# A new order of copies, scatters, zeroing and small TensorE pieces, and one VectorE instruction for each scalar product, in a graph message kernel on one core

## The chip, the cores and the metric

One NeuronCore of one Trainium2 chip runs the whole program. The metric is the device time in microseconds (us) of one execution. TensorE (PE) does matmuls, VectorE (DVE), ScalarE (ACT) and GpSimd (POOL) work on tiles in on-chip memory, and SyncE (SP) issues most of the transfers. Each engine runs its own list of instructions in order and waits at semaphores for the others.

## The reference

N = 50000 nodes with 160 numbers each (64 scalars x0, and 32 vectors x1 of 3 components), E = 25000 edges.

```python
xj0, xj1 = _split(node_features[col])                 # col = dst
m0, m1 = _tp(xj0, xj1, e0, e1, wm000, wm011, wm101, wm110)
d0, d1 = _lin(xj0, xj1, lm0, lm1)
msgs = _merge(m0 + d0, m1 + d1)
agg = jax.ops.segment_sum(msgs, row, num_segments=N)  # row = src
a0, a1 = _split(agg)
u0, u1 = _tp(x0, x1, a0, a1, wu000, wu011, wu101, wu110)   # all pairs: x0 * a0 and so on
ud0, ud1 = _lin(x0, x1, lu0, lu1)
return node_features + _merge(u0 + ud0, u1 + ud1)
...
x = _layernorm(x + gnn(x, ...), axis=-1)
```

The update `_tp` is bilinear in a node's own features and in its summed messages. So the kernel computes it for each edge, with that edge's message, and adds the results by source node. Nodes without edges keep only the linear part.

## The kernel before

The edges are cut into 49 tiles of 512 (`TILES`, `T`). A tile has three stages, spread over three rounds of `body`: the front (gather of both ends' rows by GpSimd, features, messages), the middle (the bilinear products), and the back (one 160-number row for each edge, duplicate rows merged, and four scatters that add 128 rows each to `acc` in memory). In the round of tile t every engine does the middle of tile t, mixed with the front of tile t+1 and the back of tile t-1. After the last tile a second phase, 49 blocks of 1024 nodes, adds `acc`, the linear part and the layer norm.

The middle has 8 steps s, two in each of four groups m = 0 to 3. VectorE's list for one m is fixed: `vectors(3m)`, `scalars(2m)`, `vectors(3m+1)`, `both_t(2m)`, `vectors(3m+2)`, `scalars(2m+1)`, `both_t(2m+1)`.

- `vectors(n)` (L774) multiplies what TensorE's `fill_p(n)` (L863) put into PSUM by message vectors in `RX`. The message vectors, made by the piece a1, are spread to all partitions by three transfers RX<-RX, for which the first one of a tile waits.
- `scalars(s)` (L760) multiplies four planes `PA` (copies of x0 rows, brought by SP's `copy_x0`, two transfers of 512 KB for a step) by the message's scalars a0. In steps 0, 1, 3 and 5 (`SHARED`) VectorE makes only planes 0 and 1, and GpSimd's `share` (L445) planes 2 and 3.
- `both_t(s)` (L783) multiplies six planes, filled by `fill_z(s)` (L870, L871).
- GpSimd's `add_components(m)` (L455, L457) adds three vector products to one, once `vectors(3m+2)` is done.
- TensorE contracts the products: `contract_a(s)` (L885), `sums(s)` (L907, L913) and, for the last group, `contract_b` (L894).

Between these, TensorE does 16 small pieces a round, at the points (m, point) that the table `AUX_AT` names: xt, sx0 to sx2, ft0 to ft4, xr, a1 and a0 for the front, and ul0, ul1, ud0, ud1 for the back. All but a0 use one spare PSUM bank, so each waits until ScalarE has emptied it from the piece ahead. sx0 (L946) waits for the semaphore `lx_done`, which GpSimd gives at the end of `rest_x` (L405, L409). ScalarE's copy for ul0 waits until all scatters of the tile before have landed, because it overwrites their source `UL`.

GpSimd's scatters (L436) must not overlap: each waits until the one before has landed, and blocks whatever stands behind it in GpSimd's list. The first scatter also waits until `acc` has been zeroed, by 49 transfers of 640 KB (`zero`, L602) that ScalarE issues, three after each piece of the prologue and the other 13 in the round of tile 0.

Of the kernel before, what the change touches and what calls it, by code (L numbers as in the profile page):

```python
# [25 lines left out]
SHARED = (0, 1, 3, 5)  # L26
NSH = len(SHARED)
# [28 lines left out]
def constants():  # L56
# [14 lines left out]
AUX_AT = {(0, 0): "xt", (0, 2): "sx0", (0, 3): "ul0",  # L71
# [46 lines left out]
def build(nc, x, xT, xQ, idx, srcT, attr, wm, w000, w110, wt, wl, c_sel, c_eyeb, c_eye, c_fold, c_place, c_sum,  # L118
# [4 lines left out]
    with ctx:  # L123
# [101 lines left out]
        pa_made, ps_made = sem("pa_made"), sem("ps_made")  # L225
# [22 lines left out]
        def share_after(t, s):  # L248

            return t * NSH + (SHARED.index(s) + 1)  # L250

# [4 lines left out]
        def a0_after(t):  # L256

            if isinstance(t, int) and t == 0:
                return FRONT.index("a0") + 1
            return t * NAUX + (2 * NFRONT - 2 * NAUX + ORDER.index("a0") + 1)  # L260

# [3 lines left out]
        def _(sp):  # L265
# [23 lines left out]
            def copy_x0(t, s, par):  # L289

                for h in range(2):
# [5 lines left out]
            def replicate(first, other, pos, name, done):  # L297

                sp.wait_ge(aux_evac, pos.after(name))
                for w in range(1, 4):  # L300
                    sp.dma_start(RX[32 * w:32 * w + 32, other, first:first + 3, :], RX[0:32, other, first:first + 3, :]
                                 ).then_inc(done, 16)

            def body(t, par, front):
# [17 lines left out]
            load_rows(0, first=True)  # L322
            pro = prologue_pos()
            keep_x0(-1, 1, pro)
# [6 lines left out]
            with sp.Fori(0, (TILES - 3) // 2) as i:  # L331
                body(2 * i + 1, 1, True)
                body(2 * i + 2, 0, True)
# [38 lines left out]
        def _(pool):  # L372
# [56 lines left out]
            def scatter(b, j, pos, first=False):  # L429
                pool.wait_ge(aux_evac, pos.after(f"ud{j // 2}"))  # L430
# [7 lines left out]

            def share(t, s, par):

                pool.wait_ge(pa_in[s % 4], pa_landed(t, s))
                if s == SHARED[0]:
                    pool.wait_ge(aux_evac, a0_after(t))
                half = PA[:, s % 4, 2:4, :]
                pool.tensor_tensor(half, RX[:, par, 0:1, :].to_broadcast((128, 2, T)), half, ALU.mult).then_inc(ps_made, 1)  # L445
# [22 lines left out]
            def body(t, par, back, front):  # L468
# [12 lines left out]
                if back:  # L481
                    scatter(b, 0, pos, first)
                share(t, 3, par)
# [4 lines left out]
                if back:  # L488
                    scatter(b, 1, pos)
                if gathers:  # L490
                    gather(1)
                share(t, 5, par)
                add_components(t, 2, fresh)
                if back:
                    scatter(b, 2, pos)
# [3 lines left out]
                if back:  # L499
                    scatter(b, 3, pos)  # L500
                mark_prior(t)
                add_components(t, 3, fresh)

# [11 lines left out]
            with pool.Fori(0, (TILES - 3) // 2) as i:  # L515
# [606 lines left out]
```

## Time and profile before

| | |
|---|---|
| median of 3 runs | 3425.78 us (3421.69 to 3441.05) |
| profiled execution, its own time | 3427.72 us |
| its span, first to last instruction | 3425.9 us |
| mean granted TensorE clock | 0.954 of full speed |
| busy: PE, DVE, POOL, ACT | 2890.2, 2843.0, 2477.9, 1123.4 us |
| transfers, whole program | 668.74 MB, mean 195 GB/s |

The busy figures are sums over the whole program: no engine is busy all the time, so what sets the time must be read from who waits for whom within a round. The span holds three parts: the prologue up to VectorE's first product, 49 rounds, and the node phase.

### The profile page before, as it was taken

To read this page: it belongs to the slowest core of one execution; us is meant where nothing else is said; L and a number is where in the kernel's file an instruction comes from. 1 tells how busy PE (TensorE), PEld (TensorE's weight loads), DVE (VectorE), ACT (ScalarE), POOL (GpSimd) and SP (SyncE) were. 2 spreads that over 40 slices of the span, in tenths; PEclk is the share of its full clock that TensorE was granted. 3 is DMA by queue.
4 is the path that set the end of the run, shared out by engine and by line. 5 is a ranking of instruction groups with operands and counts; after the bars stand their busy time and mean duration, and the time that the engine had idled before them with its cause. 6 is when DMAs were issued, how large, how long until landed. Compare 5 with 4: busy or idle time off the path is not lost.

```text
span 3425.9 us, 56340 instructions
## 1 busy us (share of the span) xinstructions
PE 2890.2 (84%) x19845; PEld 1086.8 (32%) x19845; DVE 2843.0 (83%) x2310; ACT 1123.4 (33%) x2757; POOL 2477.9 (72%) x1866
## 2 busy tenths in 40 slices
PE   1699898898988989989889898888998988995664
PEld 0233232332333323233233232332333333332664
DVE  0688888898888888889888898888898988985877
ACT  1233232333233323333233332332333323321667
POOL 2577787787787778778777887877887877873222
PEclk9799999999999999999999999999999999998777
DMA  9978878888787887788877888777788887887997
GB/s 294 306 176 175 183 168 174 179 180 189 162 183 170 181 186 169 171 187 178 186 165 172 190 178 176 171 172 174 174 179 187 178 185 166 183 183 241 343 348 246
DMA packets 191151, 668.74 MB, mean 195 GB/s; under 512 B 32896, under 2 KB 96384, under 8 KB 140800
## 3 DMA queue, kind: packets, MB, share of 16 engines
q1 hardware_dynamic: 111136, 555.73, 68.7%
q0 software_dynamic: 47040, 48.21, 8.1%
q10 hardware_dynamic: 32928, 64.23, 5.0%
q8 instruction: 23, 0.38, 0.0%
q14 instruction: 24, 0.20, 0.0%
HBM read 523.53 MB, written 86.70 MB: 178 GB/s over the span
## 4 chain that ended last, share of the span: by engine, by line
POOL 31%; issue 25%; PE 22%; DMA 15%; ACTq 3%; ACT 2%; DVE 1%; POOLq 1%; SPq 0%; DVEq 0%
DMA acc<-UL,sidx 14%; POOL arena L455 9%; POOL arena L445 7%; PE banks L885 6%; PE banks L907 5%; PE banks L870 4%; ACTq L602 3%; PE banks L966 3%; POOL prior L464 2%; POOL front L393 2%; POOL front L391 2%; POOL arena L457 2%; POOL acc L436 2%; POOL front L405 1%; POOL SX L409 1%
## 5 line engine op out<-in xcount | busy, mean ns | idle before, releaser
L783 DVE TENSOR_TENSOR arena<-banks,RX 128x3072 f32<-128x3072 f32 x392 | 1312.4, 3348 | 30.5 <-PE banks L871 30.5
L774 DVE TENSOR_TENSOR arena<-banks,RX 128x1024 f32<-128x1024 f32 x588 | 716.9, 1219 | 456.1 <-PE banks L863 382.1
L885 PE MATMUL banks<-arena,weights 128*32 128x512 f32 x6272 | 771.8, 611 | 0.0
L907 PE MATMUL banks<-arena,sum 128*32 128x512 f32 x4704 | 746.3, 594 | 27.8 <-POOL arena L457 25.5
L760 DVE TENSOR_TENSOR arena<-banks,arena 128x1024 f32<-128x1024 f32 (+1 forms) x392 | 684.6, 1747 | 0.0
L436 POOL DMA_INDIRECT acc<-UL,sidx x196 | 316.8, 1616 | 430.9 <-DMA acc<-UL,sidx 203.4
L913 PE MATMUL banks<-arena,weights 128*32 128x512 f32 x1176 | 554.9, 594 | 0.0
L455 POOL TENSOR_TENSOR arena<-arena 128x1024 f32<-128x1024 f32 x196 | 521.6, 2661 | 17.0 <-DVE arena L774 16.8
L445 POOL TENSOR_TENSOR arena<-RX,arena 128x1024 f32<-128x1024 f32 x196 | 493.2, 2527 | 0.7
L457 POOL TENSOR_TENSOR arena<-arena 128x1024 f32<-128x1024 f32 x196 | 465.4, 2375 | 15.4
L870 PE MATMUL banks<-RX,weights 64*128 64x512 f32 x784 | 460.6, 669 | 5.2 <-DVE arena L783 5.1
L871 PE MATMUL banks<-XT,weights 64*128 64x512 f32 x784 | 460.6, 669 | 0.0
L907 PEld LDWEIGHTS banks<-arena,sum 128*32 128x32 f32 x4704 | 192.5, 110 | 527.5 <-issue 526.0
L591 ACT ACTIVATE front<-banks 128x512 f32<-128x512 f32 (+1 forms) x245 | 146.1, 596 | 551.6 <-PE banks L951 496.6
L885 PEld LDWEIGHTS banks<-arena,weights 128*32 128x32 f32 x6272 | 166.0, 111 | 338.2 <-issue 327.3
L391 POOL DMA_INDIRECT front<-x_dram,icur x196 | 194.0, 990 | 106.2 <-issue 103.4
L591 ACT ACTIVATE UL<-banks 128x320 f32<-128x320 f32 x196 | 85.7, 437 | 555.5 <-PE banks L967 328.8
L863 PE MATMUL banks<-ST,sel 32*128 32x512 bf16 x1176 | 232.2, 392 | 2.9 <-DVE arena L774 1.5
L393 POOL DMA_INDIRECT front<-x_dram,icur x196 | 187.3, 956 | 60.8 <-issue 60.5
L951 PE MATMUL banks<-eye,front 128*128 128x128 f32 (+1 forms) x980 | 161.8, 289 | 59.4 <-ACT RX L597 39.8
L597 ACT ACTIVATE RX<-banks 32x512 f32<-32x512 f32 x294 | 172.9, 588 | 105.2 <-PE banks L961 70.6
L591 ACT ACTIVATE ST<-banks 128x512 bf16<-128x512 f32 x147 | 87.8, 597 | 300.9 <-PE banks L946 274.5
(92 smaller groups left out, 3105.2 us busy)
## 6 DMA issues: line engine op xcount, KB each, us to landing
arena<-xs SPq DMA_DIRECT2D x784, 512.0 KB, 6.4
RX<-RX SPq DMA_DIRECT2D x294, 192.0 KB
acc<-zeros ACTq DMA_DIRECT2D x49, 640.0 KB
arena<-acc SPq DMA_DIRECT2D x49, 640.0 KB, 6.9
out_dram<-arena ACTq DMA_DIRECT2D x49, 640.0 KB, 6.7
rows<-srcT_dram SPq DMA_DIRECT2D x49, 256.0 KB, 5.8
arena<-xT_dram SPq DMA_DIRECT2D x18, 512.0 KB, 6.8
front<-xT_dram SPq DMA_DIRECT2D x15, 512.0 KB, 7.4
```

The source lines that it names most:

```text
L436: pool.indirect_dma_start(acc, bass.IndirectOffsetOnAxis(ap=sidx[:, j:j + 1], axis=0), UL[:, j, :], None, compute_op=ALU.add).then_inc(sca ...
L445: pool.tensor_tensor(half, RX[:, par, 0:1, :].to_broadcast((128, 2, T)), half, ALU.mult).then_inc(ps_made, 1)
L455: pool.tensor_tensor(q, part[:, :, 0, :], part[:, :, 1, :], ALU.add).then_inc(q_half, 1)
L457: pool.tensor_tensor(q, q, part[:, :, 2, :], ALU.add).then_inc(q_made, 1)
L760: dve.tensor_tensor(PA[:, b, 0:n, :], a0_bank[:, :, 0:T].to_broadcast((128, n, T)), PA[:, b, 0:n, :], ALU.mult).then_inc(pa_made, 1)
L774: dve.tensor_tensor(out, p_banks[:, :, 0:T], by, ALU.mult).then_inc(p_made, 1)
L783: dve.tensor_tensor(ZZ[:, h, :, :].rearrange("p (n k) e -> p n k e", n=2), z_banks[:, :, 0:T].rearrange("p n (k e) -> p n k e", k=1) .to_b ...
L870: pe.matmul(z_banks[:, 0, 0:T], WT[0:64, s, :], RX[0:64, par, 0, :], start=True, stop=True)
L871: pe.matmul(z_banks[:, 1, 0:T], WT[64:128, s, :], XT[64:128, par, :], start=True, stop=True).then_inc(z_filled, 1)
L885: last = pe.matmul(acc0[32 * q:32 * q + 32, 0:T], W000[:, 4 * s + i, o:o + 32], PA[:, s % 4, i, :], start=(s == 0 and half == 0), stop=False)
L907: last = pe.matmul(acc1[32 * k:32 * k + 32, 0:T], sum4[:, 28 - 4 * s:60 - 4 * s], ZZ[:, s % 2, 3 * n + k, :], start=(s == 0 and n == 0), s ...
L913: last = pe.matmul((acc1, acc0)[n][96:128, 0:T], W110[:, c, 32 * n:32 * n + 32], QB[:, (c // 2) % 2, c % 2, :], start=(c == 0 and n == 0), ...
```

## The change

Five things change.

1. `SHARED` and `share` go. VectorE's `scalars(s)` always makes all four planes in one instruction.
2. GpSimd's list is put in a new order. Scatters 0, 1 and 2 of tile t-1 stand later in the round of tile t, and scatter 3 becomes the first thing in the round of tile t+1, ahead of `rest_x`. In the round of tile 1 all of them are later still.
3. `AUX_AT` gives most pieces another point. At the start of a round TensorE now does `contract_a` of the last step and `fill_p(1)` ahead of `fill_z(0)`; `sx0` stands ahead of `fill_p(2)`, and a0 behind `sums(6)`. For m = 1 to 3 `fill_p(3m+1)` stands ahead of the piece.
4. The zeroing goes from ScalarE's queue to SP's: 10 transfers at the start, 6 after the first copies, 16 in round 0 and 17 in round 1. In the prologue ScalarE scales the large weights after sx2 and issues the RX<-RX transfers.
5. In the loop SP issues the RX<-RX transfers between the two halves of a copy. ScalarE's duplicate count (`repeats(t, 2)`) goes from the end of a round to the start of the next.

```diff
-AUX_AT = {(0, 0): "xt", (0, 2): "sx0", (0, 3): "ul0",
-          (1, 0): "ul1", (1, 1): "ud0", (1, 2): "sx1", (1, 3): "ud1",
-          (2, 0): "sx2", (2, 1): "ft0", (2, 2): "xr", (2, 3): "ft1", (2, 4): "ft2",
-          (3, 0): "a1", (3, 1): "ft3", (3, 2): "ft4", (3, 3): "a0"}
+AUX_AT = {(0, 0): "xt", (0, 1): "sx0", (0, 3): "ul0", (0, 4): "ul1",
+          (1, 0): "ud0", (1, 1): "sx1", (1, 3): "ud1", (1, 4): "sx2",
+          (2, 0): "ft0", (2, 1): "xr", (2, 3): "ft1", (2, 4): "ft2",
+          (3, 0): "a1", (3, 1): "ft3", (3, 3): "ft4", (3, 4): "a0"}
...
@@ SP
-                        copy_x0(t + 1, s - 4, 1 - par)
+                        copy_x0(t + 1, s - 4, 1 - par, (0,))
                         if s == 4:
-                            replicate(1, 1 - par, pos, "xr", x1_in)
+                            replicate(sp, 1, 1 - par, pos, "xr", x1_in)
                         elif s == 5:
-                            replicate(4, 1 - par, pos, "a1", a1_in)
+                            replicate(sp, 4, 1 - par, pos, "a1", a1_in)
+                        copy_x0(t + 1, s - 4, 1 - par, (1,))
+                    for n in range(zeroed[s], zeroed[s + 1]) if zeroed else ():
+                        zero(n)
...
+            sp.wait_ge(zeros_made, 1)
+            for n in range(10):
+                zero(n)
             keep_x0(-1, 1, pro)
             sp.wait_ge(xs_in, 16)
             for s in range(4):
                 copy_x0(0, s, 0)
-            replicate(1, 0, pro, "xr", x1_in)
-            replicate(4, 0, pro, "a1", a1_in)
-            body(0, 0, True)
+            for n in range(10, 16):
+                zero(n)
+            body(0, 0, True, range(16, 34, 2))
+            body(1, 1, True, (32, 35, 38, 41, 45, 49, 49, 49, 49))
...
@@ GpSimd
+                if back and not first:
+                    scatter(t - 2, 3)
                 if front:
                     rest_x(f, 0)
                     rest_x(f, 1)
-                share(t, 0, par)
-                share(t, 1, par)
                 add_components(t, 0, fresh)
...
                 mark_prior(t)
                 add_components(t, 3, fresh)
+                if first:
+                    scatter(b, 2, pos)
...
@@ VectorE
-                    b, n = s % 4, 2 if s in SHARED else 4
+                    b, n = s % 4, 4
...
@@ TensorE
+                    u, v = (t, s - 1) if m else (t - 1, S - 1)
                     if m == 0 and back:
+                        contract_a(u, v)
+                        fill_p(t, 1, par, fresh)
                         pe.wait_ge(aux_evac, pos.before)
-                    fill_z(t, s, par, fresh)
+                        fill_z(t, s, par, fresh)
+                    else:
+                        fill_z(t, s, par, fresh)
+                        fill_p(t, 3 * m + 1, par, fresh)
                     pieces(m, 0)
-                    fill_p(t, 3 * m + 1, par, fresh)
```

Where the change moves instructions is plainest in the lists. GpSimd's list, from the front of a round to its first gathers (acc<-UL is a scatter, SX<-front the end of `rest_x`, arena<-RX a share, arena<-arena `add_components`, front<-x_dram a gather). Before:

```order
L405 TENSOR_TENSOR front<-front,SX 128x384
L409 TENSOR_TENSOR SX<-front,SX 128x48x8
L445 TENSOR_TENSOR arena<-RX,arena 128x1024 x2
L455 TENSOR_TENSOR arena<-arena 128x1024
L457 TENSOR_TENSOR arena<-arena 128x1024
L422 TENSOR_TENSOR front<-front,acur 128x4x4x64
...
L436 DMA acc<-UL,sidx 50176x160
L445 TENSOR_TENSOR arena<-RX,arena 128x1024
```

After (line numbers are those of the changed kernel, register and wait-only rows are left out in all these lists):

```order
L444 DMA acc<-UL,sidx 50176x160
L412 TENSOR_TENSOR front<-front,SX 128x384
L416 TENSOR_TENSOR SX<-front,SX 128x48x8
L455 TENSOR_TENSOR arena<-arena 128x1024
L457 TENSOR_TENSOR arena<-arena 128x1024
L429 TENSOR_TENSOR front<-front,acur 128x4x4x64
...
L455 TENSOR_TENSOR arena<-arena 128x1024
L457 TENSOR_TENSOR arena<-arena 128x1024
L386 COPY icur<-idx_all 128x8
L398 DMA front<-x_dram,icur 128x160
L400 DMA front<-x_dram,icur 128x160
L444 DMA acc<-UL,sidx 50176x160
```

The shares are gone, and the fourth scatter of the tile before last stands ahead of `rest_x`, where none stood; the first scatter of the last tile stands behind the first two gathers instead of right behind the features.

TensorE's list at the start of a round, from the last step's contraction to `fill_p(2)` (RX,weights and XT,weights are `fill_z(0)`, eye,front the piece xt, ST,sel a `fill_p`, the eight rows of arena,weights `contract_a`, arena,sum `sums`, the four of arena,weights `contract_b`, eyeb,SX the piece sx0). Before:

```order
L870 MATMUL banks<-RX,weights 128x512
L871 MATMUL banks<-XT,weights 128x512
L943 MATMUL banks<-eye,front 128x128 x4
L863 MATMUL banks<-ST,sel 128x512 x2
L885 MATMUL banks<-arena,weights 32x512 x8
L907 MATMUL banks<-arena,sum 32x512 x6
L894 MATMUL banks<-arena,weights 32x512 x4
L863 MATMUL banks<-ST,sel 128x512 x2
L946 MATMUL banks<-eyeb,SX 128x128 x4
```

After:

```order
L878 MATMUL banks<-arena,weights 32x512 x8
L858 MATMUL banks<-ST,sel 128x512 x2
L865 MATMUL banks<-RX,weights 128x512
L866 MATMUL banks<-XT,weights 128x512
L936 MATMUL banks<-eye,front 128x128 x4
L900 MATMUL banks<-arena,sum 32x512 x6
L887 MATMUL banks<-arena,weights 32x512 x4
L939 MATMUL banks<-eyeb,SX 128x128 x4
L858 MATMUL banks<-ST,sel 128x512 x2
```

The piece sx0, with its wait for `lx_done`, stood behind `fill_p(2)` and now stands ahead of it. `fill_z(0)` stands behind `fill_p(1)` now.

ScalarE's list in the prologue, before from ft0 to xr (acc<-zeros is the zeroing, weights<-weights the scaling):

```order
L591 ACTIVATE front<-banks 128x512 [waits aux_ready]
L602 DMA acc<-zeros 512x1x320 x3
L597 ACTIVATE RX<-banks 32x512 [waits aux_ready]
L597 ACTIVATE RX<-banks 32x512 x2
L602 DMA acc<-zeros 512x1x320 x3
```

After, from sx0 to xr:

```order
L592 ACTIVATE ST<-banks 128x512 [waits aux_ready] x3
L552 ACTIVATE weights<-weights 128x1024 [waits weights_in]
L552 ACTIVATE weights<-weights 128x2048
L552 ACTIVATE weights<-weights 128x512
L552 ACTIVATE WL<-WL 64x128 x2
L552 ACTIVATE WL<-WL 128x128
L592 ACTIVATE front<-banks 128x512 [waits aux_ready]
L598 ACTIVATE RX<-banks 32x512 [waits aux_ready]
L598 ACTIVATE RX<-banks 32x512 x2
L260 DMA RX<-RX 32x1536 [waits aux_evac]
L260 DMA RX<-RX 32x1536 x2
```

No zeroing stands between the pieces any more; the scaling and the RX<-RX issues do.

## Rows read from the trace of the kernel before

**Rows 1.** The page: chain that ended last, then the costliest groups (line, engine, tiles, count, busy us, mean ns, idle before).

```profile
POOL 31%; issue 25%; PE 22%; DMA 15%; ACTq 3%; ACT 2%; DVE 1%; POOLq 1%; SPq 0%; DVEq 0%
...
L774 DVE TENSOR_TENSOR arena<-banks,RX 128x1024 f32<-128x1024 f32 x588 | 716.9, 1219 | 456.1 <-PE banks L863 382.1
...
L436 POOL DMA_INDIRECT acc<-UL,sidx x196 | 316.8, 1616 | 430.9 <-DMA acc<-UL,sidx 203.4
...
L445 POOL TENSOR_TENSOR arena<-RX,arena 128x1024 f32<-128x1024 f32 x196 | 493.2, 2527 | 0.7
...
L863 PE MATMUL banks<-ST,sel 32*128 32x512 bf16 x1176 | 232.2, 392 | 2.9 <-DVE arena L774 1.5
```

**Rows 2.** Timeline of VectorE from 1500 us: start us, us, instruction, idle before it.

```profile
1527.82 1.23 DVE L774 TENSOR_TENSOR arena<-banks,RX 128x1024 f32<-128x1024 f32 x1 [1.27 <-DMA RX<-RX]
...
1536.62 1.22 DVE L774 TENSOR_TENSOR arena<-banks,RX 128x1024 f32<-128x1024 f32 x1 [0.83 <-PE banks L863]
...
1552.48 1.22 DVE L760 TENSOR_TENSOR arena<-banks,arena 128x1024 f32<-128x1024 f32 x1
1553.61 3.35 DVE L783 TENSOR_TENSOR arena<-banks,RX 128x3072 f32<-128x3072 f32 x1
1556.88 1.22 DVE L774 TENSOR_TENSOR arena<-banks,RX 128x1024 f32<-128x1024 f32 x1
1558.01 2.28 DVE L760 TENSOR_TENSOR arena<-banks,arena 128x2048 f32<-128x2048 f32 x1
1560.20 1.21 DVE L774 TENSOR_TENSOR arena<-banks,RX 128x1024 f32<-128x1024 f32 x1
```

**Rows 3.** Timeline of GpSimd from 1500 us, one tile's round.

```profile
1505.46 1.63 POOL L436 DMA_INDIRECT acc<-UL,sidx  x1 [0.30 <-issue]
...
1512.01 2.38 POOL L455 TENSOR_TENSOR arena<-arena 128x1024 f32<-128x1024 f32 x1
...
1517.01 1.63 POOL L436 DMA_INDIRECT acc<-UL,sidx  x1 [0.17 <-issue]
...
1527.43 1.62 POOL L436 DMA_INDIRECT acc<-UL,sidx  x1 [3.73 <-DMA acc<-UL,sidx]
1528.49 1.85 POOL L464 TENSOR_TENSOR prior<-same,earlier 128x512 f32<-128x512 f32 x1
...
1535.09 0.92 POOL L405 TENSOR_TENSOR front<-front,SX 128x384 f32<-128x384 f32 x1
...
1552.36 1.60 POOL L436 DMA_INDIRECT acc<-UL,sidx  x1 [1.94 <-ACT UL L591]
```

**Rows 4.** Timeline of TensorE in the same tile, the piece sx0.

```profile
1537.68 0.40 PE L946 MATMUL banks<-eyeb,SX 128*128 128x128 bf16 x4 [1.11 <-POOL SX L409]
```

**Rows 5.** Timeline of VectorE: first vector product of tiles 2 and 48.

```profile
226.30 1.23 DVE L774 TENSOR_TENSOR arena<-banks,RX 128x1024 f32<-128x1024 f32 x1 [1.63 <-DMA RX<-RX]
...
3068.18 1.23 DVE L774 TENSOR_TENSOR arena<-banks,RX 128x1024 f32<-128x1024 f32 x1 [1.74 <-DMA RX<-RX]
```

**Rows 6.** Chain of waits, scatters only: start us, us until the scatter landed.

```profile
277.44 11.11 DMA acc<-UL,sidx
...
3147.44 6.47 DMA acc<-UL,sidx
...
3154.78 3.36 DMA acc<-UL,sidx
```

**Rows 7.** Start of the program: ScalarE's queue, then VectorE's first product, then two stretches by engine.

```profile
31.98 24.82 ACTq L602 DMA_DIRECT2D acc<-zeros  x3
...
101.16 1.23 DVE L774 TENSOR_TENSOR arena<-banks,RX 128x1024 f32<-128x1024 f32 x1 [98.84 <-PE banks L863]
...
60.00:80.00 20.00, 3.34 (x13) 1.64 (x14) 0.00 (x0) 2.96 (x5) 0.00 (x0) 1.00 1.05 379
120.00:140.00 20.00, 10.89 (x82) 3.12 (x78) 12.65 (x7) 1.43 (x3) 15.22 (x12) 0.79 1.04 302
```

**Rows 8.** All transfers of the first 180 us.

```profile
DMA packets 32094, 53.12 MB, mean 295 GB/s; under 512 B 2556, under 2 KB 28796, under 8 KB 30424
```

More of the change, by code:

```diff
@@ L260, in a0_after, with replicate @@
             return t * NAUX + (2 * NFRONT - 2 * NAUX + ORDER.index("a0") + 1)
+        def replicate(engine, first, other, pos, name, done):
+            engine.wait_ge(aux_evac, pos.after(name))
+            for w in range(1, 4):
+                engine.dma_start(RX[32 * w:32 * w + 32, other, first:first + 3, :], RX[0:32, other, first:first + 3, :]
+                                 ).then_inc(done, 16)
         block = ctx.enter_context(nc.Block())
@@ L287, in keep_x0, with copy_x0 @@
                 sp.dma_start(xs[F0 * (1 - par):F0 * (1 - par) + F0, :], XT[64:128, 1 - par, :]).then_inc(xs_in, 16)
-            def copy_x0(t, s, par):
-                for h in range(2):
+            def copy_x0(t, s, par, halves=(0, 1)):
+                for h in halves:
                     u = F0 * par + 8 * s + 4 * h
@@ L295, in copy_x0, with zero, body @@
                                  ).then_inc(pa_in[s % 4], 16)
[L297 to L304, printed above, removed]
+            def zero(n):
+                sp.dma_start(acc[n * TN:(n + 1) * TN, :].rearrange("(p a r) c -> p a (r c)", p=P, r=2),
+                             zeros[:, :, :].to_broadcast((P, JN // 2, 2 * C))).then_inc(acc_zeroed, 16)
+            def body(t, par, front, zeroed=None):
                 pos = body_pos(t, not (isinstance(t, int) and t == 0), front)
@@ L427, in features, with scatter @@
                                    a4[:, :, 0:3, :].to_broadcast((P, J, 3, F1)), ALU.mult).then_inc(feat_pool, 1)
-            def scatter(b, j, pos, first=False):
-                pool.wait_ge(aux_evac, pos.after(f"ud{j // 2}"))
+            def scatter(b, j, pos=None, first=False):
+                if pos:
+                    pool.wait_ge(aux_evac, pos.after(f"ud{j // 2}"))
                 pool.wait_ge(sidx_made, b + 1)
@@ L487, in body @@
                     gather(0)
-                if back:
-                    scatter(b, 1, pos)
+                if back and not first:
+                    scatter(b, 0, pos)
                 if gathers:
                     gather(1)
-                share(t, 5, par)
                 add_components(t, 2, fresh)
                 if back:
-                    scatter(b, 2, pos)
+                    scatter(b, 0 if first else 1, pos, first)
                 if gathers:
@@ L499, in body @@
                 if back:
-                    scatter(b, 3, pos)
+                    scatter(b, 1 if first else 2, pos)
                 mark_prior(t)
                 add_components(t, 3, fresh)
+                if first:
+                    scatter(b, 2, pos)
             gather_start(0)
@@ L669, in body @@
                 first = isinstance(t, int) and t == 1
-                zeroing = isinstance(t, int) and t == 0
                 if front:
@@ L689, in body @@
                             repeats(t, 1)
-                        if (m, point) == (3, 3):
-                            repeats(t, 2)
-                        if zeroing and m < 2:
-                            for n in range(5 * m + point, NT - 3 * NFRONT, 10):
-                                zero(3 * NFRONT + n)
             act.wait_ge(tables_in, 32)
@@ L717, in _ @@
             tail = tail_pos()
+            repeats(TILES - 1, 2)
             acc_out(TILES - 1)
```

62 lines of the change are left out of this document (26 added, 36 removed).

## The prediction

> **What bounds the kernel now.** I read the page first, then one round in the timelines of VectorE, GpSimd and TensorE, then the chain of waits, then the start. In the page the reader is to see that no engine is busy all the time, and that the chain that ended last runs 31% through GpSimd and 15% through transfers, but only 1% through VectorE [rows 1]. VectorE's `vectors` instructions stood idle 456.1 us, 382.1 of them for a `fill_p`, and GpSimd's scatters 430.9 us, 203.4 for the scatter before [rows 1].
>
> The mean round is (3068.18 - 226.30) / 46 = 61.78 us [rows 5]. The timeline of GpSimd shows what makes it: second to third scatter 11.55 us without a wait for a landing, third to fourth 10.42 with 3.73 idle for the landing, fourth to the next first 24.93 with 1.94 idle [rows 3]; the rest is the leg from the first to the second. GpSimd is never far ahead, and the others wait for it: sx0 on TensorE waits 1.11 us for the end of `rest_x` [rows 4], and VectorE the same tile's `vectors(2)` 0.83 us behind it [rows 2].
>
> VectorE alone needs less. From start to start, `vectors` takes 1.13 us (1556.88 to 1558.01), two planes of `scalars` 1.13, four planes 2.19, `both_t` 3.27 [rows 2]. A round is 12 x 1.13 + 8 x 3.27 + 4 x 1.13 + 4 x 2.19 = 53.0 us, 8.8 less than it lasts.
>
> **The change, part by part.** *Scalar products.* VectorE gets 4 x (2.19 - 1.13) = 4.2 us a round more: 57.2. GpSimd loses four shares of 2.53 us [rows 1], 10.1 us. The four-plane form runs today, so there is no unknown here. A share is on the bound, the VectorE time is covered by idle time up to 8.8 us: this part alone gives, if nothing else holds.
>
> *TensorE's order.* `fill_p(3m+1)` ahead of the piece, and pieces no longer side by side in the one spare bank, take away reasons for VectorE's waits; no matmul is added. I cost it at nothing itself: it decides only whether a round can come down to VectorE's 57.2. Near the start of a round one small wait is new: a0 stands behind `sums(6)`, so its copy, for which `scalars(0)` waits, ends some 0.6 us late (an estimate from TensorE's list). VectorE's floor is then 57.2 + 0.7 = 57.9.
>
> *Scatters.* This is the dear part. The fourth scatter now heads GpSimd's round, and waits for the third. Queued behind it is `rest_x`, for which sx0 waits, and sx0 now stands ahead of `fill_p(2)`, for which VectorE's `vectors(2)` waits. That closes a ring through a round:
>
> - `vectors(2)` to the end of `vectors(8)`: two groups of 3 x 1.13 + 2 x 3.27 + 2 x 2.19 = 14.3, and 1.2: 29.8 us [rows 2].
> - `add_components(2)` to the second scatter: 1512.01 to 1517.01, 5.0, and 0.1 to begin: 5.1 [rows 3].
> - Second scatter to third, L1, and third to fourth, L2. Between them GpSimd has two gather pairs or `mark_prior` and `add_components(3)`, some 7 to 8 us, so landings decide.
> - Fourth scatter to the start of `rest_x` like that to the one behind it today, 1527.43 to 1528.49: 1.06 [rows 3].
> - `rest_x` to sx0: 1535.09 to 1537.68, 2.59 [rows 3, 4].
> - sx0 (0.40) and `fill_p(2)` (0.392): 0.8 [rows 1, 4].
>
> Sum: 39.4 us + L1 + L2. What is L? The trace shows it from both sides. In the quiet tail a scatter landed after 3.36 us, beside the node phase's loads after 6.47; among copies and RX<-RX transfers after 11.11 [rows 6]. The next scatter starts 0.8 behind a landing. The third scatter of today stood among such traffic, and took 10.42 to the next [rows 3]. By the list of SP the second scatter of the new order goes out some 2 us behind a copy and three RX<-RX, and 5 us ahead of the next such batch: I take nearly the slow end, 11.1. The third goes out when that batch ends and a plain copy of 1 MB begins: between 6.47 + 0.8 = 7.3 and 11.9 I take 8.7. Round: 39.4 + 11.1 + 8.7 = 59.2 us, and the bounds are 57.9 (VectorE's floor) and 39.4 + 2 x 11.9 = 63.2.
>
> The Trainium skill, DMA: Bandwidth & Descriptors, "Queues, rings and completion order", says that each DMA engine takes turns between the queues that have work, a packet at a time. That speaks for the pace of a scatter being set by what SP has queued beside it, as 3.36 against 11.11 us show; a flat price of 10.42 would make the round 60.2.
>
> Against today's 61.8 this is -2.6 us for each of the 46 rounds from tile 2 to tile 47: -121 us.
>
> *The start.* VectorE's first product began at 101.16 us; one issue of three zeroing transfers held ScalarE's queue for 24.82 us [rows 7]. With nothing between the pieces ScalarE needs from 31.98 on some 10 to 15 us, less what the scaling moves; VectorE starts near 46, 55 us earlier. But the bytes stay. 53.12 MB moved in the first 180 us [rows 8], all zeroing among them. The last zeroing transfer now stands behind the first half of round 1, with some 6 MB more ahead of it: 59 MB. At 302 to 379 GB/s [rows 7] that is 156 to 195 us; I take 188, as copies and zeroing mixed ran at 302. Only then may the first scatter go. Behind it GpSimd needs some 10 + 11 + 9 us to the fourth and 4.5 to `vectors(2)`, which lies 10.5 behind a round's start: round 2 starts at 212 instead of 226.30 [rows 5], 15 us earlier. Bounds: -45 and -5.
>
> The Trainium skill, same page, "Issuing engines are not separate DMA queues", says that transfers of any issuing engine share the same DMA engines, so that another issuer saves issue time only. By ScalarE's queue alone the start would be worth -55, by the rule no more than the bytes allow; the transfer share of 1.05 and 1.04 in both stretches [rows 7] agrees with the rule.
>
> *The end.* The last round has VectorE's 4.2 us more, and one more scatter than before is still out when it ends, 6.47 + 0.8 = 7.3 us [rows 6], in part beside the last contractions: +8. The node phase isn't touched.
>
> Duplicate count, and halves of a copy around RX<-RX: RX<-RX goes out one 512 KB half earlier, which covers today's wait of 1.27 us at a round's first product [rows 2]. That wait lies in the ring's slack, so I give nothing for it.
>
> **Sum.** 3425.9 - 121 - 15 + 8 = 3298 us. The profiled execution took 3427.72 and the runs' median is 3425.78, 0.1 us from the span; I predict 3298 for the median.
>
> **The rivals.**
> - *VectorE becomes the bound.* If both scatters of the ring land in 8 us or less, L1 + L2 < 18.5 and the ring is shorter than VectorE's work: 57.9 a round, 46 x -3.9 = -179, and 3240 us. For it: 6.47 beside loads. Against it: the scatters beside a round's own traffic took 11.11 to land, or 10.42 to the next one [rows 3, 6].
> - *The scatter ring is slower than today's (the other side).* The place is the fourth scatter ahead of `rest_x` and sx0. It decides when L1 + L2 passes 22.4 us. With both at 11.9 the round is 63.2 or, with the wait for `ul0` behind the fourth scatter's landing, a little more: 46 x +1.5 = +69, and 3487 us. For it: 11.11 us is a landing of today's rounds, and three scatters in a row now depend on such landings where one did. Against it: the third goes out beside plain copies.
> - *The change doesn't do what it says:* what GpSimd gives up is taken back by the landings, L1 + L2 near 22.4, and only start and end count: within 0.5% of 3425.9 - 7 = 3419 us.
> - *The start gives nearly all.* Zeroing done by 156 us: 30 us more than I take, 3268 us.
>
> **How the numbers follow.** Chances: 0.54 for 3298 (own range 3262 to 3373, L1 + L2 from 19.0 to 21.4), 0.20 for 3240, 0.12 for 3487, 0.06 for no change, 0.08 for the start alone giving more (3268). A measurement of this kernel tells about 0.5%, 17 us, from no change. Faster is the first, second and last: 0.82; same 0.06; slower 0.12. The range takes in VectorE's floor with a good start (3240 - 25) and reaches up to 3420, so it leaves out the slower case and a little of the rest: 3215 to 3420.
>
> **What would show it.** Right: a mean VectorE pitch of 59 us from tile 2 on; `scalars` as 392 instructions of one form, 2.28 us; GpSimd idle ahead of the second, third and fourth scatter for landings; sx0 waiting for `rest_x` by 2 us or more, and `vectors(2)` idle behind it; first product near 46 us but round 2 near 212. Wrong: `vectors(2)` without a wait (VectorE's floor), a wait for copies `PA` (the transfers), or landings of 11 us three times in a row.

## The result, and the profile of the changed kernel

The changed kernel takes 3312.7 us (median of 4 runs, 3288.23 to 3323.59) against 3433.41 for the kernel before on the same chip. The ratio is 0.9641, 95% interval 0.9577 to 0.9705: 3.6% faster. 3298 was forecast. The profiled execution has a span of 3309.0 us against 3425.9.

The page of the changed kernel: the chain that ended last, then groups with busy time, mean and idle time ahead of them.

```profile
DVE 32%; issue 25%; DMA 23%; POOL 10%; PE 8%; SPq 1%; ACT 1%; POOLq 0%; DVEq 0%; ACTq 0%
...
L755 DVE TENSOR_TENSOR arena<-banks,arena 128x2048 f32<-128x2048 f32 x392 | 894.3, 2281 | 1.1 <-ACT RX L592 0.8
L769 DVE TENSOR_TENSOR arena<-banks,RX 128x1024 f32<-128x1024 f32 x588 | 715.6, 1217 | 185.3 <-DMA RX<-RX 115.3
...
L455 POOL TENSOR_TENSOR arena<-arena 128x1024 f32<-128x1024 f32 x196 | 492.9, 2515 | 520.2 <-DVE arena L769 520.2
...
L444 POOL DMA_INDIRECT acc<-UL,sidx x196 | 316.6, 1615 | 311.4 <-DMA acc<-UL,sidx 145.5
```

VectorE's vector products (L769, L774 before) idle 185.3 us where they idled 456.1 [rows 1], and the wait for a `fill_p` is no longer the chief one. In the chain that ended last GpSimd's share fell from 31% to 10%, VectorE's rose from 1% to 32% and that of transfers from 15% to 23%, 21% of it landings of scatters. GpSimd now has 520 us of idle time ahead of `add_components`.

One round, GpSimd first (`rest_x` is L412 and L416), then the product of TensorE's sx0 and the `fill_p(2)` behind it (L858), then VectorE's first, third (`vectors(2)`) and ninth (`vectors(8)`) vector products:

```profile
1508.71 1.62 POOL L444 DMA_INDIRECT acc<-UL,sidx  x1
...
1518.01 1.62 POOL L444 DMA_INDIRECT acc<-UL,sidx  x1 [2.63 <-DVE arena L769]
...
1527.43 1.61 POOL L444 DMA_INDIRECT acc<-UL,sidx  x1 [1.72 <-DMA acc<-UL,sidx]
1528.49 1.51 POOL L412 TENSOR_TENSOR front<-front,SX 128x384 f32<-128x384 f32 x1
1530.63 0.91 POOL L416 TENSOR_TENSOR SX<-front,SX 128x384 bf16<-128x384 f32 x1 [0.63 <-ACT SX L581]
...
1556.78 1.62 POOL L444 DMA_INDIRECT acc<-UL,sidx  x1 [0.31 <-issue]
...
1567.45 1.62 POOL L444 DMA_INDIRECT acc<-UL,sidx  x1 [0.17 <-issue]
...
1577.19 1.63 POOL L444 DMA_INDIRECT acc<-UL,sidx  x1 [3.06 <-DVE arena L769]
...
1586.54 1.61 POOL L444 DMA_INDIRECT acc<-UL,sidx  x1 [1.62 <-DMA acc<-UL,sidx]
```

```profile
1531.67 0.40 PE L939 MATMUL banks<-eyeb,SX 128*128 128x128 bf16 x4 [0.82 <-POOL SX L416]
1531.99 0.39 PE L858 MATMUL banks<-ST,sel 32*128 32x512 bf16 x2
```

```profile
1524.14 1.23 DVE L769 TENSOR_TENSOR arena<-banks,RX 128x1024 f32<-128x1024 f32 x1 [0.79 <-DMA RX<-RX]
...
1532.43 1.23 DVE L769 TENSOR_TENSOR arena<-banks,RX 128x1024 f32<-128x1024 f32 x1 [0.47 <-PE banks L858]
...
1561.07 1.22 DVE L769 TENSOR_TENSOR arena<-banks,RX 128x1024 f32<-128x1024 f32 x1
```

The ring that the prediction drew stands here link by link. The second scatter goes out at 1567.45, the third 9.74 us later, the fourth 9.35 after that. In the round before, from the fourth to `rest_x` 1.06, to sx0 3.18, to `vectors(2)` 0.76. From there to the end of `vectors(8)` (1562.29) 29.86, and 5.16 to the second scatter. Sum: 59.11 us. The releaser DVE that is named ahead of the third scatter isn't one: in the kernel a scatter waits for no product, and the last thing that it waits for is the landing of the scatter before it. The chain of waits of the changed kernel shows what ended the wait: start, us, what.

```profile
1508.71 8.48 DMA acc<-UL,sidx
1518.01 8.62 DMA acc<-UL,sidx
1527.43 1.61 POOL acc L444
```

These two scatters take 8.5 and 8.6 us to land, and the next starts 0.8 later.

The start: VectorE's first product of tiles 0, 2, 3 and 48 and `vectors(2)` of tile 2 (222.06), and GpSimd's first scatter.

```profile
53.04 1.23 DVE L769 TENSOR_TENSOR arena<-banks,RX 128x1024 f32<-128x1024 f32 x1 [50.72 <-DMA RX<-RX]
...
194.60 1.22 DVE L769 TENSOR_TENSOR arena<-banks,RX 128x1024 f32<-128x1024 f32 x1 [18.82 <-DMA RX<-RX]
...
222.06 1.23 DVE L769 TENSOR_TENSOR arena<-banks,RX 128x1024 f32<-128x1024 f32 x1 [19.65 <-PE banks L858]
...
274.82 1.23 DVE L769 TENSOR_TENSOR arena<-banks,RX 128x1024 f32<-128x1024 f32 x1 [2.15 <-DMA RX<-RX]
...
2948.80 1.22 DVE L769 TENSOR_TENSOR arena<-banks,RX 128x1024 f32<-128x1024 f32 x1
```

```profile
190.32 1.62 POOL L444 DMA_INDIRECT acc<-UL,sidx  x1 [29.38 <-DMA acc<-zeros]
```

The kernel before, first product of tile 3:

```profile
289.05 1.23 DVE L774 TENSOR_TENSOR arena<-banks,RX 128x1024 f32<-128x1024 f32 x1 [2.06 <-DMA RX<-RX]
```

Tile 3 begins at 274.82 where it began at 289.05, and tile 48 at 2948.80 where it began at 3068.18 [rows 5]. So the difference of the spans, -116.9 us, is -14.2 up to tile 3, 45 rounds of 59.42 for 61.76, -105.1, and an end of 360.2 for 357.7, +2.5.

### The profile page after: what moved, and what is told of

It reads as the page before. It is cut to its first block, busy times and chain, and to the rows that moved or that the text cites. A ratio compares the mean times of both kernels' runs of the same rounds, so it can differ in the third digit from the quotient of the medians.

```text
span 3309.0 us, 55874 instructions
## 1 busy us (share of the span) xinstructions
PE 2840.4 (86%) x19845; PEld 1083.5 (33%) x19845; DVE 3027.6 (91%) x2310; ACT 1117.3 (34%) x2757; POOL 2027.1 (61%) x1670
## 4 chain that ended last, share of the span: by engine, by line
DVE 32%; issue 25%; DMA 23%; POOL 10%; PE 8%; SPq 1%; ACT 1%; POOLq 0%; DVEq 0%; ACTq 0%
DMA acc<-UL,sidx 21%; DVE arena L778 17%; DVE arena L769 11%; DVE arena L755 4%; POOL arena L455 3%; POOL acc L444 2%; PE banks L878 2%; PE banks L900 1%; PE banks L865 1%; POOL front L412 1%; POOL SX L416 1%; PE banks L858 1%; DMA RX<-RX 1%; SPq L300 1%; PE banks L939 1%
## 5 line engine op out<-in xcount | busy, mean ns | idle before, releaser
L755 DVE TENSOR_TENSOR arena<-banks,arena 128x2048 f32<-128x2048 f32 x392 | 894.3, 2281 | 1.1 <-ACT RX L592 0.8
L769 DVE TENSOR_TENSOR arena<-banks,RX 128x1024 f32<-128x1024 f32 x588 | 715.6, 1217 | 185.3 <-DMA RX<-RX 115.3
L455 POOL TENSOR_TENSOR arena<-arena 128x1024 f32<-128x1024 f32 x196 | 492.9, 2515 | 520.2 <-DVE arena L769 520.2
L878 PE MATMUL banks<-arena,weights 128*32 128x512 f32 x6272 | 810.0, 609 | 0.0
L865 PE MATMUL banks<-RX,weights 64*128 64x512 f32 x784 | 451.5, 656 | 198.6 <-DVE arena L778 198.6
L906 PE MATMUL banks<-arena,weights 128*32 128x512 f32 x1176 | 552.6, 592 | 0.0
L457 POOL TENSOR_TENSOR arena<-arena 128x1024 f32<-128x1024 f32 x196 | 467.1, 2383 | 15.4
L866 PE MATMUL banks<-XT,weights 64*128 64x512 f32 x784 | 451.5, 656 | 0.0
L878 PEld LDWEIGHTS banks<-arena,weights 128*32 128x32 f32 x6272 | 177.7, 111 | 373.8 <-issue 373.8
L858 PE MATMUL banks<-ST,sel 32*128 32x512 bf16 x1176 | 233.1, 393 | 30.7 <-DVE arena L769 29.3
L400 POOL DMA_INDIRECT front<-x_dram,icur x196 | 188.1, 960 | 59.7 <-issue 59.4
L865 PEld LDWEIGHTS banks<-RX,weights 64*128 64x128 f32 x784 | 117.7, 188 | 290.5 <-DVE arena L778 262.5
L729 ACT ACTIVATE arena<-arena 128x160 f32<-128x160 f32 x392 | 166.6, 507 | 23.2 <-POOL arena L541 22.6
```

The source lines that it names most:

```text
L455: pool.tensor_tensor(q, part[:, :, 0, :], part[:, :, 1, :], ALU.add).then_inc(q_half, 1)
L457: pool.tensor_tensor(q, q, part[:, :, 2, :], ALU.add).then_inc(q_made, 1)
L755: dve.tensor_tensor(PA[:, b, 0:n, :], a0_bank[:, :, 0:T].to_broadcast((128, n, T)), PA[:, b, 0:n, :], ALU.mult).then_inc(pa_made, 1)
L769: dve.tensor_tensor(out, p_banks[:, :, 0:T], by, ALU.mult).then_inc(p_made, 1)
L865: pe.matmul(z_banks[:, 0, 0:T], WT[0:64, s, :], RX[0:64, par, 0, :], start=True, stop=True)
L866: pe.matmul(z_banks[:, 1, 0:T], WT[64:128, s, :], XT[64:128, par, :], start=True, stop=True).then_inc(z_filled, 1)
```

## The experiments

For each kernel: its ratio to the kernel before, and from its profile the mean round (first product of tile 8 to that of tile 44, over 36), then means over the rounds from tile 3 to tile 46: the time from the fourth scatter to the next first, from second to third and from third to fourth, and VectorE's idle time in a round. Each ratio is to the kernel before as it ran beside that kernel.

| kernel | ratio [95%] | round | 4th-1st | 2nd-3rd | 3rd-4th | idle |
|---|---|---|---|---|---|---|
| kernel before | 1 | 61.63 | 26.11 | 11.56 | 11.35 | 8.06 |
| changed kernel | 0.9641 [0.9577, 0.9705] | 59.45 | 29.49 | 9.57 | 9.53 | 1.97 |
| the same again | 0.9695 [0.9657, 0.9733] | 59.84 | 29.66 | 9.77 | 9.68 | 2.46 |
| `rest_x` first | 0.9472 [0.9445, 0.9499] | 58.32 | 25.65 | 9.72 | 12.21 | 0.99 |
| RX<-RX first | 0.9465 [0.9423, 0.9507] | 58.00 | 29.83 | 8.77 | 8.62 | 0.65 |
| both | 0.9439 [0.9411, 0.9466] | 58.07 | 25.52 | 8.83 | 13.04 | 0.77 |
| shares back | 0.9556 [0.9506, 0.9606] | 58.68 | 29.85 | 7.44 | 10.25 | 5.84 |
| 3/8 of copies out | 0.9394 [0.9360, 0.9428] | 57.97 | 31.85 | 7.36 | 7.99 | 0.60 |
| both, shares 1, 3 | 0.9211 [0.9187, 0.9235] | 56.39 | 24.93 | 8.83 | 12.93 | 1.07 |
| RX first, shares 1, 3 | 0.9231 [0.9210, 0.9252] | 56.40 | 29.25 | 8.80 | 8.66 | 1.14 |
| both, shares 0, 1, 3, 5 | 0.9152 [0.9129, 0.9174] | 55.90 | 25.47 | 7.10 | 11.69 | 2.42 |
| both, shares 0, 1, 3 | 0.9282 [0.9256, 0.9308] | 56.66 | 25.49 | 8.81 | 12.97 | 2.10 |
| before + scalar part | 0.9884 [0.9847, 0.9920] | 61.12 | | | | 3.54 |
| before + start | 0.9880 [0.9828, 0.9931] | 61.90 | | | | 8.22 |

**The changed kernel again**, as the measure for those below.

> The changed kernel again, beside the next three, as their measure. Theory A (the round is a ring through the second, third and fourth scatter, rest_x, sx0 and vectors(2)): 0.964 of the kernel before, mean pitch of VectorE's first product 59.4 us from tile 3 on, vectors(2) idle some 0.8 us a round. Theory B (the round is bound by the RX<-RX transfers that VectorE's first product of a round waits for): the same time.

3332.99 us, ratio 0.9695: 0.6% above the first ratio. The two intervals overlap, though 0.9641 lies just below the second. A gap of 0.4 us between the rounds of two executions of one kernel is what a round can't tell.

**`rest_x` ahead of the fourth scatter.**

```diff
-                if back and not first:
-                    scatter(t - 2, 3)
                 if front:
                     rest_x(f, 0)
                     rest_x(f, 1)
+                if back and not first:
+                    scatter(t - 2, 3)
```

> The changed kernel with rest_x ahead of the fourth scatter in GpSimd's round; nothing else. Theory A: sx0's wait for rest_x is gone and with it vectors(2)'s idle time; the round falls from 59.4 to VectorE's 57.2 plus what is left of the wait for RX<-RX (0.9) and 0.2 of others, 58.3: 45 rounds by -1.1 us, -50 us or -1.5%. Theory B: vectors(2)'s idle time only moves into the first product's wait, which grows from 0.9 to 1.6 us; within 0.3% of the changed kernel.

3258.49 us, 2.3% less than the changed kernel measured again (0.9472 / 0.9695). VectorE's rows of two rounds now have one wait each, and none for a `fill_p`:

```profile
1497.58 1.22 DVE L769 TENSOR_TENSOR arena<-banks,RX 128x1024 f32<-128x1024 f32 x1 [0.72 <-DMA RX<-RX]
...
1555.97 1.23 DVE L769 TENSOR_TENSOR arena<-banks,RX 128x1024 f32<-128x1024 f32 x1 [1.04 <-DMA RX<-RX]
```

So the ring did bind, as theory A says, and the round of 58.3 is the one that it gave: with the scatter behind `rest_x` its wait falls where nobody waits, and the round is VectorE's work and the wait for RX<-RX. The time fell by more than its 1.5%, as the changed kernel measured beside it had a round of 59.84 and not 59.4.

**RX<-RX ahead of both halves of the copy**, in steps 4 and 5. (Where the first half stood, SP raises a semaphore that nobody waits for. That half now also goes out only when the piece xr or a1 is ready, so the edit moves RX<-RX forward and this half back.)

```diff
-                        copy_x0(t + 1, s - 4, 1 - par, (0,))
                         if s == 4:
                             replicate(sp, 1, 1 - par, pos, "xr", x1_in)
...
-                        copy_x0(t + 1, s - 4, 1 - par, (1,))
+                        copy_x0(t + 1, s - 4, 1 - par)
```

> The changed kernel with the three RX<-RX transfers ahead of both halves of the copy in steps 4 and 5, instead of between them; nothing else. Theory A: the first product's wait (0.9 us) goes, but lies in the ring's slack, so that vectors(2)'s idle time grows by the same 0.9 us: no change within 0.3%. Theory B: 45 rounds by -0.9 us, -40 us or -1.2%.

3247.55 us, 2.4% less, where theory A had said no change and theory B -1.2%. The bytes are the same. The page of this kernel, the chain and the products, then the landings of all scatters:

```profile
DVE 51%; issue 27%; PE 12%; DMA 4%; POOL 3%; ACT 1%; DVEq 1%; SPq 0%; ACTq 0%; POOLq 0%
...
L755 DVE TENSOR_TENSOR arena<-banks,arena 128x2048 f32<-128x2048 f32 x392 | 893.6, 2280 | 27.6 <-ACT RX L592 27.6
...
L769 DVE TENSOR_TENSOR arena<-banks,RX 128x1024 f32<-128x1024 f32 x588 | 712.2, 1211 | 99.6 <-DMA RX<-RX 69.2
```

```profile
DMA to landing us min/median/max: 3.4/7.7/13.3
```

In the changed kernel that last line reads, for all its scatters:

```profile
DMA to landing us min/median/max: 3.3/8.5/13.3
```

The median time from issue to landing of RX<-RX, on the same pages, falls from 8.1 to 3.1 us. The wait for RX<-RX is gone from the middle of the program, and with it the wait for `fill_p(2)`, since the two intervals between the scatters of the ring went from 9.8 and 9.7 us (9.6 and 9.5 in the first measurement) to 8.8 and 8.6. What is left is VectorE's own work and 0.60 us at `scalars(0)` for a0. The round of 58.0 is the floor of 57.9 that the prediction worked out for VectorE. Neither theory had this: A's ring did bind and B's wait is real, but both left out that the order of SP's transfers also moves the scatters, which is what opened the ring.

**Both edits together.**

> Both edits: rest_x ahead of the fourth scatter, and RX<-RX ahead of both halves. Theory A: the ring and the other wait are both gone, 57.4 to 57.6 us a round: -85 us or -2.6% against the changed kernel, near 3225 us. Theory B: as with RX<-RX first alone, -1.2%. Theory C (waits for copies or for ul0 take their place): less than either of these, with new idle time at vectors(4) or vectors(5).

3248.34 us, a round of 58.07, where theory A had said 57.4 to 57.6: no more gain than from RX<-RX first alone, because either way VectorE is the bound. Against `rest_x` first the wait for RX<-RX (0.9 us) went and the 0.6 for a0 came: 0.25 us a round. That is all that the wait itself costs where VectorE is the bound. In the changed kernel it lay in the ring's slack, so there the edit's worth lay in the scatters.

**Less transfer.** Planes 1 to 3 of the second half of each copy are left out and stay zero, so their products are missing from the output.

```diff
+                    k = 1 if h else 4
-                    sp.dma_start(PA[64 * h:64 * h + 64, s % 4, :, :].rearrange("p i e -> p (i e)"),
+                    sp.dma_start(PA[64 * h:64 * h + 64, s % 4, 0:k, :].rearrange("p i e -> p (i e)"),
```

> The changed kernel with three of the four planes left out of the second half of every copy of x0 rows (they stay zero, so the sum misses those products): 5.2 MB instead of 8.4 MB a round on SP's queue. All instructions stay. Theory A (a scatter's landing is paced by the copies queued beside it): L1 + L2 fall from 18.7 us to 15 or less, the natural lengths of 7.2 and 7.9, the ring opens, and the round falls to 57.4 to 58 us, -3% with the start. Rival (a scatter takes its 8 to 9 us whatever runs beside it): L1 + L2 stay at 18 or more, and the round changes only by the wait for RX<-RX, nothing as that lies in slack.

3229.21 us. The scatters of the ring follow each other in 7.4 and 8.0 us, 15.4 in sum where the rival had said 18 or more, and the ring opens: theory A. A scatter's landing depends on the copies beside it. The round is 57.97, VectorE's own work and 0.6 us of waiting again.

**The scalar part undone in the changed kernel**, four shares on GpSimd as before.

```diff
+SHARED = (0, 1, 3, 5)
...
-                    b, n = s % 4, 4
+                    b, n = s % 4, 2 if s in SHARED else 4
```

> The changed kernel with the four shares given back to GpSimd, at the old places relative to add_components; the new order stays. VectorE needs 53.0 us a round again, GpSimd 10.1 more. Theory A (GpSimd's ring of scatters, 39.4 + L1 + L2): in the ring VectorE's two groups give back 2.1 us, the share of step 5 adds 2.5 between the second group and add_components(2), the ring gets no shorter, and GpSimd's own round (four landings' worth of scatters plus 24.9 of work) is 60 to 62 us: 1% to 3% slower than the changed kernel. Rival (VectorE's work bounds the changed kernel): faster, by up to 4.2 us a round or 5%.

3289.67 us: not slower by 1 to 3%, but 1.4% faster than the repeated changed kernel (0.9556 / 0.9695), or 0.9% faster than its first measurement, with which the interval overlaps. The page:

```profile
L787 DVE TENSOR_TENSOR arena<-banks,RX 128x1024 f32<-128x1024 f32 x588 | 714.9, 1216 | 374.2 <-PE banks L876 246.3
```

VectorE's vector products idle twice as long, and still the round is shorter. VectorE's work doesn't set it: `vectors(2)` waits for `fill_p(2)` in every round, 3.3 us in the mean, so the ring still sets it. GpSimd's rows in that ring are the share of step 5 (L459), the second scatter and the third:

```profile
1521.49 2.39 POOL L459 TENSOR_TENSOR arena<-RX,arena 128x1024 f32<-128x1024 f32 x1
...
1528.81 1.63 POOL L450 DMA_INDIRECT acc<-UL,sidx  x1 [0.15 <-issue]
...
1535.81 1.62 POOL L450 DMA_INDIRECT acc<-UL,sidx  x1 [0.30 <-issue]
```

The legs of the ring, means against the repeated changed kernel, show where the time went. From `vectors(2)` to the end of `vectors(8)` it takes 29.2 us for 30.2: `scalars(1)` and `scalars(3)` stand there and are 1.06 us shorter each, but a new wait of 1.0 us takes half of that back. From there to the second scatter it is 7.1 for 5.2, since the share of step 5 stands in between. So the legs other than L1 and L2 grew by about 0.9 us together; that they would not shrink, theory A had right. What paid is L1, second scatter to third: 7.4 us for 9.8, with no wait for the landing in the round shown. L2 is 10.3 for 9.7. The second scatter goes out 1.9 us later after `vectors(8)`, and so at another moment of SP's transfers, and lands sooner. No run here moves that moment alone, so why it lands sooner stays open.

**The scalar part alone, on the kernel before.**

```diff
-SHARED = (0, 1, 3, 5)
+SHARED = ()
```

> The kernel before with the first part alone: VectorE makes all scalar products, GpSimd none; all orders and the start are the old ones. If GpSimd's length bounds the kernel before: its round falls from 61.8 by up to 10.1 us, and VectorE's 57.2 plus its waits for fill_p in the old TensorE order (1 to 3 us) come to bound: 58.5 to 60 us, -80 to -150 us against the kernel before, which would be most of the change's gain. Rival (the new order is what gives): 61 us or more, within 1.5% of the kernel before.

3397.66 us, 1.2% faster, half of the least that was expected of GpSimd's length, and a round of 61.1: the rival, that the new order is what gives, came true. In the old order GpSimd was short of time, and giving 10.1 us away helps; but the products then wait for RX<-RX and a `fill_p`:

```profile
1511.77 1.22 DVE L762 TENSOR_TENSOR arena<-banks,RX 128x1024 f32<-128x1024 f32 x1 [2.30 <-DMA RX<-RX]
1517.50 1.23 DVE L762 TENSOR_TENSOR arena<-banks,RX 128x1024 f32<-128x1024 f32 x1 [2.31 <-PE banks L851]
```

**The start alone, on the kernel before**: zeroing in SP's queue (all of it up to round 0, earlier than in the change), ScalarE free for its pieces.

```diff
+            for n in range(10, 16):
+                zero(n)
+            body(0, 0, True, (16, 20, 24, 28, 32, 36, 40, 44, 49))
```

> The kernel before with the start alone: zeroing on SP's queue (10, then 6, then all 33 others in round 0, as the old order of scatters needs them early in round 1), scaling behind sx2, RX<-RX of the prologue from ScalarE's queue. Theory (the bytes bound the start): VectorE's first product near 53 us instead of 101, but round 3 starts only 10 to 20 us earlier than before; -0.3% to -0.6%. Rival (ScalarE's held queue was the cost): -45 us, -1.3%.

3399.59 us, -1.2% (0.7 to 1.7%) where 0.3 to 0.6% was expected and the rival had said 1.3%. Its first scatter went out at 165.2 us and tile 3 began at 260.77, 28 us earlier than before: more than the theory's 10 to 20, less than the rival's 45. The round is unchanged within what a round can tell. The change puts 17 of its zeroing transfers into round 1 and pays 190.3 for it.

**Shares back with both reorderings**: first two of them, `SHARED = (1, 3)`.

> rest_x ahead of the fourth scatter, RX<-RX ahead of both halves of its copy, and besides the scalar products of planes 2 and 3 of steps 1 and 3 of each tile back on GpSimd. Theory C: with the two reorderings the round (58.0 us) stands at VectorE's own work, 57.2 and the wait for a0. Then two shares back on GpSimd take 2 x 1.06 = 2.1 us off a round: some 56 us, 90 us less than with the reorderings alone, near 3155, ratio to the kernel before about 0.92. Theory D: the ring through the scatters is only just under 58.0; it too loses 2.1 us of scalars(1) and scalars(3) between vectors(2) and vectors(8), but the scatters land later beside VectorE's and GpSimd's new order, and the gain is under 0.7%.

3158.48 us, 2.4% less than with the reorderings alone, round 56.39: theory C. VectorE was the bound, and the round gives back 1.7 of the 2.1 us.

**The same with the fourth scatter still first.**

> RX<-RX ahead of both halves, shares of steps 1 and 3 back on GpSimd, but the fourth scatter still ahead of rest_x. Theory C: the ring (fourth scatter, rest_x, sx0, vectors(2)) was 58 or a little under with RX<-RX early; it loses the 2.1 us of scalars and binds at about 56 to 57: within 0.7% of the first kernel of this call. If the two are 2% apart, the place of the fourth scatter still costs about what it costs in the changed kernel.

3169.82 us, 0.4% more, with a round of 56.40: with RX<-RX early the place of the fourth scatter hardly matters.

**All four shares.**

> As the run before it, but all four shares (steps 0, 1, 3 and 5) back on GpSimd, as in the kernel before. Theory C: VectorE's own work falls to 53 us, but GpSimd's grows by 10.1 us, and shares 0 and 5 stand where GpSimd has no wait to hide them in: the ring through GpSimd binds again near 57 to 58.5, so this is no faster than two shares, ratio 0.93 to 0.945. Theory E (every share on GpSimd is free once the scatters wait less): round 54 to 55, ratio under 0.91.

3139.47 us, the fastest kernel of this study, 8.5% less than the kernel before and 5.1% or 5.6% less than the changed one (0.9152 against 0.9641 or 0.9695). Neither theory held: it is faster than two shares, and the round is not 55. GpSimd's list of one round from its second scatter on has hardly a hole:

```profile
1481.76 1.62 POOL L450 DMA_INDIRECT acc<-UL,sidx  x1 [0.16 <-issue]
...
1488.76 1.62 POOL L450 DMA_INDIRECT acc<-UL,sidx  x1 [0.30 <-issue]
...
1497.40 0.92 POOL L418 TENSOR_TENSOR front<-front,SX 128x384 f32<-128x384 f32 x1 [0.94 <-ACT SX L599]
1499.74 0.91 POOL L422 TENSOR_TENSOR SX<-front,SX 128x384 bf16<-128x384 f32 x1 [1.41 <-ACT SX L599]
1500.81 1.61 POOL L450 DMA_INDIRECT acc<-UL,sidx  x1 [0.16 <-issue]
1501.87 5.26 POOL L459 TENSOR_TENSOR arena<-RX,arena 128x1024 f32<-128x1024 f32 x2
```

**Three shares**, that of step 5 back to VectorE.

> As the run with four shares, but the share of step 5 is VectorE's again: three shares (steps 0, 1 and 3) on GpSimd. Theory C: with four shares GpSimd was the bound, a round of 55.9 us with hardly a wait on it; without one share of 2.4 to 2.6 us it has 53.4, and VectorE's own work is 53.0 + 1.1 and 0.6 for a0, 54.7. So VectorE bounds near 54.7 to 55.3: 0.6 to 1.2 us a round less, 30 to 55 us, near 3095, ratio about 0.902. Theory F: the share of step 5 lay beside a landing anyway (with four shares the second to third scatter took 7.1 us, with none 8.8): the round stays within 0.4 us of 55.9 or of the 56.4 of two shares, and the ratio is 0.913 to 0.923.

3173.22 us, by its ratio 0.8% slower than two shares and 1.4% slower than four; both theories fell. The same places of GpSimd in that kernel:

```profile
1502.97 1.63 POOL L450 DMA_INDIRECT acc<-UL,sidx  x1 [1.97 <-DMA acc<-UL,sidx]
...
1511.21 0.92 POOL L418 TENSOR_TENSOR front<-front,SX 128x384 f32<-128x384 f32 x1 [0.51 <-ACT SX L598]
1515.02 0.92 POOL L422 TENSOR_TENSOR SX<-front,SX 128x384 bf16<-128x384 f32 x1 [2.90 <-ACT SX L598]
```

GpSimd wasn't the bound with four: without the share it waits longer for a landing (1.97) and for ScalarE (2.90 for 1.41), so that share had been free for it. L1 again is shorter with the share of step 5 ahead of the second scatter, 7.1 for 8.8. A reckoning that holds for these kernels is VectorE's work plus its idle time: 55.9 - 2.42 = 53.5 with four shares, 56.66 - 2.10 = 54.6 with three, 56.39 - 1.07 = 55.3 with two. A share takes about 1 us off VectorE; the share of step 0 brings about 1 us of waiting back, that of step 5 only 0.3. The new waits are for a `fill_p`, and between 600 and 2800 us TensorE itself waits 15.6 us in all for a share with three and 26.1 with four, never with two; that this is all of the cause is not shown.

## Why the prediction was right, and where it missed

*The round.* 59.2 was forecast, 59.42 came. The sum was right because two misses went against each other: L1 + L2 was 19.1 us, not 19.8 (9.6 and 9.5 for 11.1 and 8.7), and the fixed legs were 40.0 in the round shown and 40.3 in the mean, not 39.4. That these cancelled was luck. `rest_x` to sx0 takes 3.18 for 2.59: right behind a scatter the first instruction of `rest_x` is recorded with 1.51 us, where it had 0.92 behind other work, and the prediction joined a leg of 1.06 measured behind a scatter to one measured without. The other legs of the round shown (29.86, 5.16, 1.06, 0.76) came within 0.1; in the mean `vectors(2)` to `vectors(8)` has 0.2 us of waits in it. The two landings were also told apart, nearly the slow end for one and the middle for the other, and came out alike. That the ring and not VectorE set the round follows from `rest_x` first: the one link taken out gave 2.3%.

*The rival of VectorE's floor* (3240 us, L1 + L2 under 18.5) missed by 0.6 us of scatters: with RX<-RX first L1 + L2 is 17.4 and that rival's time nearly comes, 3247.55 us.

*The wait for RX<-RX* is the step that failed. The prediction counted it as lying in the ring's slack and gave nothing for its place in SP's queue. The wait itself is worth 0.25 us a round once VectorE is the bound. But the order of the same transfers moves L1 and L2 by 0.8 to 1.1 us each, and the half copy that the change still leaves ahead of RX<-RX costs 2.4%. The Trainium skill, DMA: Bandwidth & Descriptors, "Queues, rings and completion order", says that each DMA engine alternates between queues with work, packet by packet; that scatters change their pace with what SP has queued beside them agrees with it. Which of the packets stand in the way no run here tells.

*The scalar part.* "This part alone gives" held for the order of before (-1.2%), but in the order that it came with it costs 0.9% to 1.4%. The prediction had the two longer instructions of the ring in its 29.8, but took them as covered and didn't ask what the ring is without them. Nor would its own terms have told: by them the shares back on GpSimd make the fixed legs no shorter, and they didn't get shorter. What they gave is in L1, 7.4 us for 9.8: the prediction placed the second scatter against SP's transfers once, and didn't ask how that place moves when work ahead of it goes. By difference the new order of pieces, copies and scatters makes the gain: 0.9556 / 0.988 = 0.967 with the shares left on GpSimd. The start in that quotient is not quite the same in both.

*The start.* The first product was to come near 46 us and came at 53.04, after a wait for RX<-RX. ScalarE issues the second three of them right behind eight copies of x0 rows in SP's queue:

```profile
39.35 1.83 ACTq L260 DMA_DIRECT2D RX<-RX  x3
```

```profile
35.68 5.81 SPq L294 DMA_DIRECT2D arena<-xs  x8
```

From issue to the product it is 13.7 us. The prediction named no time for that transfer; that the copies beside it made it slow is argued, not shown. Zeroing done at 188: first scatter at 190.32. Round 2 was to begin at 212, with `vectors(2)` 10.5 behind. Its first product stood earlier, at 194.60, after 18.82 us idle for an RX<-RX that stands among the zeroing in SP's queue; then `vectors(2)` waited 19.65 us and came at 222.06 for the forecast 222.5. The four scatters took 26.4 us instead of 30, which made up for the later zeroing and the longer way to `vectors(2)`. So -15 was -14.2 at tile 3. The Trainium skill, DMA: Bandwidth & Descriptors, "Issuing engines are not separate DMA queues", says that another issuer saves only the time to issue. The trace agrees in the main: VectorE began 48 us earlier, and 14 of them were left when the scatters were under way. With the zeroing all in round 0, as in the start alone, 28 were left, so the place of the zeroing in the queue decides too.

*The end* gave +2.5 for +8. From tile 48's first product to the last landing it takes 94.4 us for 90.0, +4.4, near VectorE's 4.2: the additional scatter, at 3008.59, landed after 3.5 us while TensorE was still contracting. The node phase was 1.9 us shorter.

*What would show it.* Pitch, the one form of `scalars` (392, 2281 ns) and the wait at `vectors(2)` came as said. GpSimd is idle ahead of the third and fourth scatter, but not ahead of the second, for which the landing was long past (10.67 us). sx0 waited 0.82 us, not 2: TensorE had the contractions of the last step to do in the meantime, and that idle time was not the measure of the ring.

## What to carry to other kernels

Where small transfers stand on a ring, the order of the large ones in another queue is a term of the sum: price it, and don't call it hidden because the wait it serves has slack. Ask of each instruction that is moved or lengthened what it does to the moment at which the transfers of the ring go out: taking the same work off GpSimd cost 0.9% to 1.4% in one order and gave 1.2% in another. Once an order removes the waits, look again at how the work is split.

## What the runs showed that was not expected

An indirect scatter landed after a median of 8.5 us in the changed kernel, 7.7 when three RX<-RX transfers went ahead of 1 MB of copies instead of into its middle, and 6.6 when `rest_x` went ahead of the fourth scatter besides, with the same bytes each time. Their mere order took the scatters of the ring from 9.6 and 9.5 to 8.8 and 8.6 us apart, about half of what leaving out 3/8 of the copied bytes did (7.4 and 8.0). It stays open whether the order acts through fewer packets beside the scatter or through the time at which SP issues the copies behind. The time at which the scatter itself goes out counts as well: with the share of step 5 ahead of the second scatter, that scatter goes out 1.9 to 2.3 us later after `vectors(8)`, and L1 is 7.4 and 7.1 us where it is 9.8 and 8.8 without.
